# Spectral mixing ordered by y-mode groups, with the first chunk's transposes set between the groups

**Profiler page.** One profiled execution on the slowest core, in us unless ns is written; L12 is line 12 of the kernel. 1 busy time (PEld: TensorE's weight loads), 2 busy tenths in 40 slices (PEclk: granted clock), 3 DMA queues, 4 the chain that ended last, 5 costly groups with the idle time before them and its releaser, 6 DMA issues.

```text
span 1665.6 us, 53291 instructions
## 1 busy us (share of the span) xinstructions
PE 1456.1 (87%) x23654; PEld 1096.8 (66%) x23654; DVE 1071.4 (64%) x1695; ACT 903.1 (54%) x1385; POOL 264.5 (16%) x143
## 2 busy tenths in 40 slices
PE   6889998698799995897899967887999889876998
PEld 6768886267587872566787844676878656665444
DVE  1348888664378886663599876734888815653565
ACT  2234335773477776753677768725777602213664
POOL 1010000770000004830100027501000003000000
PEclk9879999799599997897899988997999989676999
DMA  4015667994269999961599999643999991003440
GB/s 145 2 53 210 230 246 281 406 381 160 84 232 370 355 369 381 421 242 48 186 363 382 363 377 411 261 156 128 326 360 382 354 381 54 1 1 100 164 143 25
DMA packets 160144, 397.08 MB, mean 238 GB/s; under 512 B 12657, under 2 KB 15217, under 8 KB 146865
## 3 DMA queue, kind: packets, MB, share of 16 engines
q1 hardware_dynamic: 109232, 293.07, 48.1%
q10 hardware_dynamic: 50688, 100.67, 16.0%
HBM read 266.70 MB, written 127.01 MB: 236 GB/s over the span
## 4 chain that ended last, share of the span: by engine, by line
PE 77%; DVE 8%; DMA 5%; issue 3%; SPq 3%; ACT 2%; POOL 0%; DVEq 0%; ACTq 0%; POOLq 0%
PE bank L732 15%; PE bank L718 14%; PE bank L679 11%; PE bank L742 6%; PE bank L694 6%; PE bank L709 6%; PE bank L789 3%; PE bank L890 3%; PE bank L913 3%; DMA u_scratch<-area_x 3%; SPq L497 2%; DMA area_o<-u_scratch 2%; PE bank L737 2%; PE bank L658 2%; DVE area_pt L1215 2%
## 5 line engine op out<-in xcount | busy, mean ns | idle before, releaser
L718 PEld LDWEIGHTS bank<-gi,area_pt 96*64 96x64 f32 x4096 | 224.2, 138 | 52.2 <-issue 46.2
L718 PE MATMUL bank<-gi,area_pt 96*64 96x128 f32 x4096 | 238.8, 275 | 5.1 <-ACT area_pt L971 4.1
L1156 DVE COPY area_x<-bank 128x288 f32<-128x288 f32 (+1 forms) x128 | 72.1, 572 | 162.8 <-PE bank L679 110.3
L1174 DVE BATCH_NORM_STATS2 stats<-area_x 128x6 f32<-128x512 f32 x256 | 158.8, 679 | 8.5 <-ACT area_x L977 8.0
L1498 POOL COPY area_s<-area_o 128x1728 f32<-128x1728 f32 x28 | 45.5, 1627 | 711.7 <-PE bank L709 400.8
L1174 DVE BATCH_NORM_STATS2 stats<-area_v 128x6 f32<-128x512 f32 x256 | 158.1, 676 | 0.0
L977 ACT ACTIVATE area_x<-bank,wb_now 128x512 f32<-128x512 f32 x160 | 99.4, 684 | 100.6 <-PE bank L742 62.5
L1156 DVE COPY area_pt<-bank 96x384 f32<-96x384 f32 (+1 forms) x192 | 107.3, 594 | 63.3 <-PE bank L718 49.8
L977 ACT ACTIVATE area_v<-bank,wb_now 128x512 f32<-128x512 f32 x128 | 80.9, 683 | 119.4 <-PE bank L742 70.8
L1524 POOL TENSOR_SCALAR area_o<-area_o,scf 128x512 f32<-128x512 f32 x48 | 99.2, 2069 | 266.1 <-DVEq L1274 248.2
L732 PEld LDWEIGHTS bank<-fyi,area_x 64*128 64x128 f32 x2048 | 119.3, 188 | 29.2 <-issue 20.3
(11 more groups left out here) (194 smaller groups left out, 2540.6 us busy)
## 6 DMA issues: line engine op xcount, KB each, us to landing
area_v<-u_scratch SPq DMA_DIRECT2D x100, 1024.0 KB, 9.9
area_o<-u_scratch SPq DMA_DIRECT2D x57, 1024.0 KB, 11.3
area_x<-u_scratch SPq DMA_DIRECT2D x54, 1024.0 KB, 9.2
u_scratch<-area_v ACTq DMA_DIRECT2D x48, 1024.0 KB, 7.6
u_scratch<-area_x ACTq DMA_DIRECT2D x48, 1024.0 KB, 8.7
area_x<-comb_scratch SPq DMA_DIRECT2D x32, 512.0 KB, 5.1
u_scratch<-area_v SPq DMA_DIRECT2D x12, 1024.0 KB, 7.9
u_scratch<-area_x SPq DMA_DIRECT2D x12, 1024.0 KB, 15.4
```

The lines of the kernel that those rows point to most:

```text
L718: mm = pe.matmul(ps[cols, k * P:(k + 1) * P], src[:, 4 * n + k, cols], gi[0:96, h * P:(h + 1) * P], start=True, stop=True)
L1156: return dve.tensor_copy(dst, src)
L1174: dve.bn_stats(stats[:, cols], outs(c, g, bq)).then_inc(stat_done, 1)
```

**Old kernel.**

| what | value |
|---|---|
| median of three runs | 1670.3 us (1667.53 to 1670.43) |
| the profiled execution's own time | 1667.45 us |
| span of the profile | 1665.6 us, granted TensorE clock 0.903 in the mean |
| PE (TensorE matmul) busy | 1456.1 us, 87% |
| DVE (VectorE) busy | 1071.4 us, 64% |
| ACT (ScalarE) busy | 903.1 us, 54% |
| chain that ended last | PE 77%, of it the mixing (L694) 6% and the transposes (L709) 6% |

**Computes.**

```python
def _fourier_layer(v, W1, W2):
    B, C, Sx, Sy = v.shape                      # 64, 32, 64, 64
    x_ft = jnp.fft.rfft2(v)
    out1 = jnp.einsum('bixy,ioxy->boxy', x_ft[:, :, :M1, :M2], W1)    # M1 = M2 = 12
    out2 = jnp.einsum('bixy,ioxy->boxy', x_ft[:, :, -M1:, :M2], W2)
    out_ft = jnp.zeros((B, C, Sx, Sy // 2 + 1), jnp.complex64)
    out_ft = out_ft.at[:, :, :M1, :M2].set(out1)
    out_ft = out_ft.at[:, :, Sx - M1:, :M2].set(out2)
    return jnp.fft.irfft2(out_ft, s=(Sx, Sy))
for i in range(4):
    x1 = _fourier_layer(v, W1, W2)
    v = batch_norm(x1 + einsum('bcxy,cd->bdxy', v, w_w[i]) + w_b[i])  # Relu in the first three layers
```

**Patch.** Mixing takes the y-mode group as the outer index: six groups of four jobs again, now (kyg, half), and each bank holds three x groups of one kyg. When both halves of a kyg are mixed, the first chunk's eight transposes of this kyg can run; those of kyg 0 stand behind mix(1, 0), those of kyg 1 behind mix(2, 0), and those of kyg 2 stay in INV_FIRST. Each is now a job of one transpose in a bank of its own (24 jobs of one in place of eight jobs of three). Two of ScalarE's Relu quarters move to positions 12 and 28 of MIX.

```diff
+def first_back(kyg):
+    return [("back0", kyg, bq, ri) for bq in range(BQ) for ri in range(2)]
+
+def mix_jobs(kyg, half):
+    return [("mix", kyg, half, k) for k in range(4)]
+
 def inverse_jobs(c, first=False, last=False):
     if first:
-        return [("back", 0, *j[2:]) for j in back] + [("idftx", 0, *j[2:]) for j in idft]
+        return first_back(2) + [("idftx", 0, *j[2:]) for j in idft]
...
-MIX = [("mix", gs, k) for gs in range(GS) for k in range(4)]
+MIX = mix_jobs(0, 0) + mix_jobs(0, 1) + mix_jobs(1, 0) + first_back(0) + mix_jobs(1, 1) + mix_jobs(2, 0) + first_back(1) + mix_jobs(2, 1)
...
-                if kind == "back" and seg is INV_FIRST and j == 0:
-                    return -1
+                if kind == "back0" and seg[j][2:] == (0, 0):
+                    return -1 if seg is INV_FIRST else place(seg, "mix", seg[j][1], 1, 3)
+                if kind == "idftx" and seg is INV_FIRST and seg[j][2] == 0:
+                    return place(seg, "back0", 2, BQ - 1, 1)
...
-                    gs = job[1]
+                    _, kyg, half, _ = job
...
-                    for kyg in range(KYG):
+                    for n in range(3):
+                        gs = 3 * half + n
                         for ri in range(2):
                             for k in range(4):
                                 rows = slice(k * C, (k + 1) * C)
                                 for t in range(4):
                                     at = (((gs * KYG + kyg) * 4 + t) * 2 + ri) * C
                                     x_at = (gs * M + 4 * kyg + t) * XB + (1 - ri) * B
-                                    mm = pe.matmul(four[k][t * C:(t + 1) * C, kyg * P:(kyg + 1) * P], w_mix[rows, at:at + C],
+                                    mm = pe.matmul(four[k][t * C:(t + 1) * C, n * P:(n + 1) * P], w_mix[rows, at:at + C],
                                                    xs[rows, x_at:x_at + P], start=(ri == 0), stop=(ri == 1))
+                elif kind == "back0":
+                    _, kyg, bq, ri = job
+                    if (kyg, bq, ri) == (0, 0, 0):
+                        pe.wait_ge(t_zero, 1)
+                    at = kyg * 576 * CHUNKS + bq * 144 + ri * 48
+                    mm = pe.transpose(ps[0:96, 0:P], os_[:, at:at + 96], ident[:, :])
...
             if kind == "mix":
-                _, gs, k = job
-                dst = os_[:, :].rearrange("p (g q m k) -> p g m q k", g=KYG, m=3 * B2, k=KX)[:, :, :, :, 4 * gs + k]
-                src = ps[:, 0:384].rearrange("p (g m q) -> p g m q", g=KYG, m=2 * B2)
+                _, kyg, half, k = job
+                dst = os_[:, :].rearrange("p (g q m n k) -> p g n m q k", g=KYG, m=3 * B2, n=GS, k=4)[:, kyg, 3 * half:3 * half + 3, :, :, k]
+                src = ps[:, 0:384].rearrange("p (n m q) -> p n m q", n=3, m=2 * B2)
                 copy(dst[:, :, 0:4], src)
                 return neg(dst[:, :, 4:6], src[:, :, 0:2])
+            if kind == "back0":
+                _, kyg, bq, ri = job
+                at = bq * 32 + ri * M + 4 * kyg
+                return copy(turned[0:96, :].rearrange("p (o m) -> p o m", o=C)[:, :, at:at + 4],
+                            ps[0:96, 0:P].rearrange("p (m o) -> p o m", o=C))
...
-                run(MIX, at_mix(m), 0, m is not None and {22: first(0)})
-                run(INV_FIRST, at_inv(m), 0, m is not None and {4: first(1), 10: first(2), 14: first(3)})
+                run(MIX, at_mix(m), 0, m is not None and {12: first(0), 28: first(1)})
+                run(INV_FIRST, at_inv(m), 0, m is not None and {8: first(2), 14: first(3)})
```

More of the change, by code:

```diff
@@ L698, in product @@
                     if bq == 0 and ri == 0:
[L699 to L702, removed]
+                        pe.wait_ge(stage_cp, i * 2 + c if m is None else m * STAGED + i * 2 + (STAGED + c))
                     for kyg in range(KYG):
@@ L705, in product @@
                         src = stage[c % 2][:, at:at + 96]
-                        if seg is INV_FIRST:
-                            at += kyg * 576 * (CHUNKS - 1)
-                            src = os_[:, at:at + 96]
                         mm = pe.transpose(ps[0:96, kyg * P:(kyg + 1) * P], src, ident[:, :])
```

**Forecast.** TensorE alone, at half clock, was taken to bound the mixing stage. Net +4.9 us in each of three layers with Relu and +0.7 in the one without summed to about +15 us: 1685 us, range 1674 to 1695.

**Outcome.** New time over old: 1.0138, so slower.

The changed kernel takes 1692.5 us (median of four runs, 1689.48 to 1695.63) beside 1669.84 us for the kernel before: 1.0138 times, 95% interval 1.0117 to 1.0159, or 22.7 us slower. The profiled execution took 1695.63 us, its span is 1693.8 us, and the mean granted clock fell from 0.903 to 0.891. TensorE's matmul busy time rose from 1456.1 to 1472.8 us.

What follows compares the result with a forecast made beforehand.

Steps and rivals of the forecast that it cites:

- The stop of 4.9 us with a Relu, 2.8 without: Inside mixing, twice a layer: TensorE waits 4.9 us for ScalarE's emptying and Relu in three layers, less in the layer without.
- One issue gap of 1.0 us hides in each stop: Inside mixing: each wait hides one 1.0 us gap in TensorE's issue, leaving 3.9 us each, 7.8 a layer with Relu.
- The way to a faster kernel: Inside mixing: instruction supply runs ahead during waits, all gaps (34.0 us) are swallowed, kernel near 1663 us; faster given 0.12.
- 4.2 us saved a layer behind mixing: Behind the last mixing group: first emptying to inverse x transform falls from 8.5 to 4.3 us, with eight transposes left.
- 1.25 us a layer given back at half clock: Inverse x transform: starting at 451.5, before the clock returns at 454, it runs 2.5 us at half speed, losing 1.25.
- The layer without a Relu nearly free, +0.7 us: The layer without Relu: pays 1.8 us twice inside mixing and saves 2.9 us behind it, net +0.7 us.
- Mixing at half clock: Mixing stage: TensorE alone sets its time, at granted clock 0.50, which is 1.2 GHz.

**Why the forecast held, and where its sizes were off.**

The forecast was slower, 1685 us in a range of 1674 to 1695; measured were 1692.5 us, 22.7 slower (1.0138 times, 1.0117 to 1.0159) where 15 were forecast.

The main cause: eight transposes stand directly behind a mixing group, use the banks that this group has just filled, and hold the banks that the next group needs, so TensorE, which carries the stage, stops mixing twice a layer. In the three layers with a Relu each stop was 4.8 us, in the first layer 2.9, and mixing grew from 138.7 to 169.5 us in four layers. With all transposes put back behind mixing, and the new order and small jobs kept, the kernel took 1671.01 us beside 1667.32 for the kernel before in the same runs: 1.0017 times (0.9998 to 1.0036). With one stop in place of two it took 1677.35, 1.0061 times.

Point by point:

- *The stop of 4.9 us with a Relu, 2.8 without.* Right: 4.8 and 2.9 in the trace (in one of the six stops with a Relu, 1.05 us of this is an issue gap ahead of the transposes). ScalarE's Relu of 2.07 us, placed between the emptying of the first and the second of its transposed banks, ends these stops (six waits of 1.8 us, 10.8 in all). With the two Relu quarters moved behind the last transposed bank the kernel took 1681.2 us, 11.3 less by the medians and 8.8 less when each kernel is held against the kernel before of its own runs. So two fifths to half of the loss was one position in ScalarE's list; the kernel was still 13.9 us slower than the kernel before, with stops of 2.9 us.
- *One issue gap of 1.0 us hides in each stop, 8 us in all.* A little too much: the gaps fell from 34.0 to 27.7 us, 6.3 less. Mixing grew by 30.8 us where 27.0 were forecast: by 5.2 in the first layer and by 6.7, 9.2 and 9.7 in the others, forecast at 3.6 and three times 7.8. Another part of the excess is a term that the forecast did not have: TensorE's time in the mixing products rose by 2.8 us (95.7 to 98.5). The three kernels with stops have 98.0 to 98.5 there and the two without 95.7 and 96.0, but why is open. The way to a faster kernel, by which the waits swallow all the gaps, did not come: 27 of 33 remain.
- *4.2 us saved a layer behind mixing.* Nearly right: transposes to transform went from 24.4 to 9.4 us in four layers, 3.8 a layer (3.2 in the first). The transform of the second layer started 4.6 us after the first emptying, forecast at 4.3.
- *1.25 us a layer given back at half clock.* This term was the worst sized, by a factor: 8.2 us in four layers, 2.9, 2.6, 2.5 and 0.2, where 5 were forecast. The forecast let the clock come back at the same time after mixing as before. It came back later: in the second layer 8 to 10 us behind the start of the last transposes, where before it took 5. The fourth layer lost little only because its transform had been slow before too.
- *The layer without a Relu nearly free, +0.7 us.* Not so: it lost 4.8 us. Mixing grew by 5.2 there (forecast at 3.6), the transposes took only 3.2 less (4.2) and the transform 2.9 more (1.25).
- *Mixing at half clock.* True of the second layer. In the others mixing began at a granted clock of 1.00 and kept it for some 5 to 9 us, in the kernel before. The pace hardly depended on it: a burst of 127 or 128 pairs took 1.9 us or 2.8, and the next burst began 3.5 to 4.3 us after its start in either case.

The sum by rows is +30.8 for mixing, -15.0 for the transposes, +8.2 for the transform, +24.0 us in these three stretches of the four layers, against a forecast of +27.0, -16.8 and +5.0. The three errors point the same way, so none hid another. The further 4.2 us of the profiled span lie outside these stretches, and no run ties them to the change.

That fewer transposes in front of the transform cost it clock shows most clearly in the first layer, where no Relu interferes, in one profiled execution of each kernel: behind 24 transposes the 128 products took 7.36 us, behind 16 they took 7.32, behind eight 10.16, and 9.55 with the Relu quarters moved. In the other layers of the kernel with all 24 behind mixing, idle time that a Relu caused is mixed in, and what sets the moment of the rise stays open. The Trainium skill, in "TensorE: Matmul & The Clock Gate", section "What's actually happening", has it that the default state of the clock is throttled and activity releases it. Behind mixing this trace agrees: the granted clock is 0.50 when the second layer's transform starts and 1.00 once it has run for some microseconds. Inside mixing it does not: in the kernel before TensorE was busy for 22.57 of 29 us there and the granted clock stayed at 0.50.

The gaps inside mixing come after bursts of mostly 127 or 128 pairs of weight load and product and last 0.7 to 1.0 us and more. The DMA records of the trace tie them to TensorE's instructions. One queue of the kind "instruction" moved 185 packets of 16.4 KB, and TensorE ran 47,308 instructions (23,654 products and as many weight loads), 255.7 for each packet. In the kernel before, one such packet sets out during each burst that a gap follows, and in all 33 gaps the next burst starts 1.2 to 1.6 us after that packet has landed. In the changed kernel no packet sets out inside any of the eight stops: in the one from 432.82 to 437.61 a packet lands at 433.45 and the next sets out only at 439.34, after mixing has gone on. So a stop let the supply run ahead by one packet at most, and could hide one gap and not a layer's. This is read from the times of the packets; no run changed the supply. The Trainium skill, in "Runtime: NRT & Kernel Launch", section "Instruction fetch mechanics", says that the instruction stream is refilled in blocks of 256 instructions and that crossing a block is mostly hidden. The block agrees with the packets; the hiding does not hold here, since 34.0 us of gaps stood in the four mixing stages before.

**What to carry to other kernels.**

Work moved into a stage that one engine carries is free only if it takes neither the banks that this engine has just filled nor those that it needs next; count the banks of the rotation before moving it, since work that fills the whole rotation always meets the group just finished. A placement that leaves the next group's banks free was not tried here. In an engine that empties banks in list order, a long independent operation belongs behind the last bank that someone waits for: here that one shift was worth 9 to 11 us. Price a saving in front of a stage at the clock which that stage will then be granted.

**What the runs showed of the hardware that was not expected.**

- Mixing with 32x32 weights starts at full clock and loses it while the stage goes on. In the second layer of the kernel before the granted clock was 0.63 in the first microsecond (413 to 414) and 0.50 from then on, though the products before had run at 1.00; in the fourth it was 1.00 from 1107 to 1115, 0.85 from 1115 to 1117 and 0.50 behind that.
- The mixing stage of the kernel before goes at the pace of TensorE's instruction packets: one of 16.4 KB in each burst, and the next burst 1.2 to 1.6 us after its landing, at either clock.
- A pause of 1.5 us in TensorE's work shortly after the clock had risen was followed by half clock again (granted clock 1.00 in 454 to 456, 0.55 in 456 to 458, in the second layer with all transposes put back behind mixing). The kernel before shows the same in its fourth layer, where TensorE idled 1.95 us:

```profile
1144.00:1146.00 2.00, 1.05 (x10) 0.79 (x8) 1.34 (x3) 1.90 (x2) 1.63 (x1) 1.00 1.04 395
1146.00:1148.00 2.00, 1.00 (x10) 1.00 (x12) 0.00 (x0) 0.94 (x2) 0.00 (x0) 0.78 1.05 391
1148.00:1150.00 2.00, 2.00 (x24) 2.00 (x22) 0.00 (x0) 0.60 (x1) 0.00 (x0) 0.50 1.06 394
```

Its transform took 8.88 us there, against 7.2 to 7.4 in the other layers.
